# Slot copies issued from two queues, and gathers that start block by block

## The chip, the cores and the metric

The program runs on one core of one Trainium2 chip. The metric is the time of one execution on the device in microseconds. The engines are TensorE (PE in the profile, PEld its weight loads), VectorE (DVE), ScalarE (ACT), GpSimd (POOL) and SyncE (SP). A "q" behind a name is that engine's queue, from which DMAs are issued too.

## What is computed

One layer of graph attention over 12500 nodes of 128 features and 200000 edges, sorted by their target, with 4 heads of 32:

```python
h = relu(layernorm(x)) @ W_node.T          # (12500, 4, 32)
e = edge_attr @ W_edge.T                   # (200000, 4, 32)
att = leaky_relu(sum(concat(h[src], h[dst], e) * a, -1), 0.2)
m = maximum(segment_max(att, dst), 0)
ex = exp(att - m[dst])
denom = segment_sum(ex, dst) + (200000 - deg) * exp(-m)
out = x + segment_sum(ex / denom[dst] * h[src], dst)
```

## The kernel before

A **front** (stage one, to about 104 us) normalises and projects the nodes and writes a table to HBM with one row per node: 128 features and 4 scores of the source side, 528 bytes. It also makes small rows of integers on single partitions, from which the main loop reads its places and counts into registers: `place_row`, `ready_row` and `reuse_row` (lines 468 to 485 on VectorE, 562 on ScalarE).

The edges are cut into **tiles** of 128, 1563 of them, and the targets into 98 blocks of 128 nodes. A tile whose targets lie in more than one block of nodes is used once for each, so there are more **slots** than tiles: 1664 (`NS`). The **main loop** runs over 52 **groups** of 32 slots, each of two **halves** of 16, each of two **batches** of 8.

Three steps bring a slot's rows to VectorE:

- Pool **gathers** a tile (line 153): one indirect DMA fetches 128 rows of the table, by the tile's sources, into one of 32 places of a ring in SBUF. Gathers stand in **blocks** of 8 (`BLK`), 196 of them. Each of four semaphores (`s_g`, `READY` = 4) counts the landings of every fourth block. The first 16 gathers are issued in the front.
- SyncE **copies** slots from the ring into one of three halves (lines 783 to 803), 8 copies to a batch, 66 KB each.
- VectorE computes scores (`scores`, line 1108 on, its copies' wait at 1114 and the addition at 1116), running maxima, and the weighted rows (`weighted_rows`, 1209 to 1213); ScalarE computes the exponentials between them (1040, 1044). TensorE adds the slots of a half into the accumulators' shape (969, 972) and VectorE adds that to the accumulators (1248).

The order around the change is written out by hand, one program for each engine:

Pool (lines 885 to 894) goes through the blocks k in order. From k = 4 on it waits until block k-4 has landed and until the slots that use the same places of the ring have been copied; that count comes from a register, loaded for eight blocks at a time:

```python
pool.wait_ge(s_g[k % READY], 16 * BLK * (k // READY))
pool.wait_ge(s["copied"], reuse[i % 8])
for t in range(k * BLK, min((k + 1) * BLK, N_TILES)):
    gather(t)
```

SyncE's round for a group g is: flags, now and then edge rows, an edge load (1024 KB, line 818), a store of edge scores (823, once ScalarE has evacuated them), then twice a load of slot keys (512 KB, 808) and the copies of a half, 2g+3 and 2g+4. `copies` waits until VectorE has used up the buffer of the half (`vals`), loads the batch's registers, waits until the batch before has been copied, waits on all four semaphores of gathers, and issues 8 copies; then the second batch.

ScalarE's round is: evacuate edge scores (1020), the two exponentials (1040, 1044), the rescale factor (1050), evacuate the targets' scores (1024). It issues no DMA in the main loop.

VectorE's round is: scores of the group, which wait for its 32 slots to be copied (1114), maxima, the accumulators' additions of the half before, weighted rows of the first half, one-hot matrices, additions, weighted rows of the second half.

A last stage divides by the denominators and adds x.

Of the kernel before, what the change touches and what calls it, by code (L numbers as in the profile page):

```python
# [14 lines left out]
P = 128  # L15
# [3 lines left out]
NS = TB * P  # L19
# [17 lines left out]
READY = 4  # L37
# [12 lines left out]
def gat_kernel(nc, x, src, tiles, tile_ends, ea, w_node, w_edge, a, out):  # L50
# [12 lines left out]
    with ctx:  # L63
# [29 lines left out]
        block_row, place_row, ready_row, reuse_row = rows_i[0:1, :], rows_i[32:33, :], rows_i[64:65, 0:READY * (NS // BATCH)], rows_i[96:97, 0:NS // BLK]  # L93
# [63 lines left out]
        with ExitStack() as stage:  # L157
# [88 lines left out]
            with nc.Block() as block_:  # L246
# [73 lines left out]
                def _(dve):  # L320
# [147 lines left out]
                    link(V.tensor_scalar(ready_base[64:65, :], iota[64:65, 0:TB], -1.0, 512.0, ALU.add, ALU.mult))  # L468
                    ready = ready_row.rearrange("p (b q) -> p b q", q=READY)
                    dve.wait_ge(s_lag_ps, 1)  # L470
                    for n, (c0, c1) in enumerate(QUADS):
                        b0, b1 = c0 * P // BATCH, c1 * P // BATCH
                        V.tensor_tensor(ready[:, b0:b1, :], LAG_BANK[n][64:65, BATCH - 1:(c1 - c0) * P:BATCH].unsqueeze(2).broadcast_to((1, b1 - b0, READY)),
                                        iota[64:65, P + 32:P:-BLK].unsqueeze(1).broadcast_to((1, b1 - b0, READY)), ALU.add).then_inc(s_ready, 1)
                    dve.wait_ge(s_ready, NQ)
                    link(V.tensor_scalar(ready_row, ready_row, 5, 7, ALU.logical_shift_right, ALU.logical_shift_left))
# [8 lines left out]
                    link(V.tensor_scalar(reuse_row, reuse_row, 3, 7, ALU.logical_shift_right, ALU.logical_shift_left))  # L485
# [8 lines left out]
                def _(act):  # L494
# [63 lines left out]
                    def lag_rows_out():  # L558
                        act.wait_ge(s_lag_ps, 1)
                        for n, (c0, c1) in enumerate(QUADS):  # L560
                            S.copy(place_row[:, c0 * P:c1 * P], LAG_BANK[n][32:33, 0:(c1 - c0) * P]).then_inc(s_lag_row, 1)
                        S.copy(reuse_row, bank[4][96:97, 0:NS // BLK]).then_inc(s_lag_row, 1)
# [154 lines left out]
        s_copied = sem("x_copied_to_out")  # L717
# [10 lines left out]
        with ExitStack() as stage:  # L728
            def ssem(name):
# [8 lines left out]
                     "ex enm drop drop_diag drop_ps carry alpha scaled vals_h vals_ex vals sum_ps added copied").split()  # L738
# [16 lines left out]
            s_place = ssem("places_made")  # L755

# [23 lines left out]
            with nc.Block() as block:  # L780
                @block.sync
                def _(sp):
                    def copies(h, batches=range(GS // BATCH)):
# [4 lines left out]
                        for b in batches:  # L788
                            n = h * (GS // BATCH) + b
                            if n >= READY:  # L790
                                _, ready = nc.values_load_multi_w_load_instructions(
                                    ready_row[:, n * READY:(n + 1) * READY], engines=[mybir.EngineType.SP], min_val=16 * BLK, max_val=16 * BLK * -(-NB_TILES // READY))
                            else:
                                ready = [16 * BLK] * (n + 1)
                            _, places = nc.values_load_multi_w_load_instructions(
                                place_row[:, n * BATCH:(n + 1) * BATCH], engines=[mybir.EngineType.SP], min_val=0, max_val=RING - 1,
                                skip_runtime_bounds_check_because="the front masks the places with the ring's length less one")
                            if n:
                                sp.wait_ge(s["copied"], 16 * BATCH * n)
                            for q, landed in enumerate(ready):  # L800
                                sp.wait_ge(s_g[q], landed)
                            for j, place in enumerate(places):
                                sp.dma_start(halves[:, h % 3, b * BATCH + j, :], ring[:, ds(place, 1), :].rearrange("p o r -> p (o r)")).then_inc(s["copied"], 16)
# [30 lines left out]
                    def start(g):  # L834
                        load_keys(0)
                        load_keys(1)
                        for t in range(AHEAD):
                            if t < 4:
                                copies(t // 2, [t % 2])
# [10 lines left out]
                    def body(g, prev, nxt, second):  # L850
# [15 lines left out]
                        if g.n in COPY_AT:  # L866
                            n = COPY_AT.index(g.n)
                            sp.dma_start(out_g[n, :, :], x_out[n, :, :]).then_inc(s_copied, 16)
# [4 lines left out]
                    def finish(g):  # L873
                        sp.wait_ge(s["vals"], 2 * g.n)
                        sp.wait_ge(s["copied"], 16 * NS)
# [8 lines left out]
                def _(pool):  # L884
                    for k in range(FRONT // BLK, NB_TILES):
                        if k >= RING // BLK:
                            i = k - RING // BLK
                            if i % 8 == 0:
                                _, reuse = nc.values_load_multi_w_load_instructions(
                                    reuse_row[:, i + 1:i + 9], engines=[mybir.EngineType.Pool], min_val=16 * BATCH, max_val=16 * NS)  # L890
                            pool.wait_ge(s_g[k % READY], 16 * BLK * (k // READY))
                            pool.wait_ge(s["copied"], reuse[i % 8])
# [120 lines left out]
                def _(act):  # L1013
# [37 lines left out]

                    def start(g):
# [4 lines left out]
                        for t in range(2, AHEAD - 2):  # L1057
                            edge_scores_out(t)
                        turned_out(0)
                        for t in range(AHEAD - 2, AHEAD):  # L1060
                            edge_scores_out(t)
                        targets_out(g + 1)

                    def body(g, prev, nxt, second):
# [3 lines left out]
                        rescale_factor(g)  # L1068
                        if nxt and (g.n + 2) % CG == 0 and (g.n + 2) // CG < NCH:
# [3 lines left out]
                        if nxt and (g.n + 1) % CG == 0:  # L1073
                            turned_out((g.n + 1) // CG)

# [3 lines left out]
                def _(dve):  # L1079
# [29 lines left out]
                    def scores(g):  # L1109
# [4 lines left out]
                        dve.wait_ge(s["copied"], (g.n + 1) * (16 * G))  # L1114
# [179 lines left out]
        with ExitStack() as stage:  # L1294
# [13 lines left out]
            with nc.Block() as block:  # L1308
# [13 lines left out]
                def _(pool):  # L1322
                    pool.wait_ge(s_copied, 16 * ADDED)
# [85 lines left out]
```

## Time and profile before

| | |
|---|---|
| median of 3 runs | 2157.39 us (2156.13 to 2162.05) |
| the profiled execution | 2157.48 us |
| its span, first to last instruction | 2155.5 us |
| granted TensorE clock, mean | 0.724 of full speed |
| DMA queues: q1 (SyncE's) / q0 (Pool's) | 251.35 MB / 107.57 MB |

The span is what the page's shares refer to. An engine's busy time holds its instructions alone; for Pool a gather counts as long as its descriptors are made, not until its data has landed. "Idle before" is the time in which the engine stood still ahead of the instructions of a group, with what ended it; "issue" means that nothing which the profile shows was waited for. A DMA in the timeline is shown with the time that its issuing took.

### The profile page before, as it was taken

The page shows a single profiled execution, that of the slowest core. Times are in us where ns is not written, and L with a number is a line of the kernel's source. Part 1 is how long each engine was busy: PE and PEld are TensorE (multiplying, and loading weights), DVE is VectorE, ACT ScalarE, POOL GpSimd, SP SyncE. Part 2 cuts the span into 40 slices and gives each one's busy share as a digit, 9 for nine tenths or more (in the row PEclk, how much of TensorE's full clock was granted, in tenths as well). Part 3 has the DMA queues.
Part 4 walks back from the last instruction along what each step waited for, and adds up shares of the span by engine and source line. Part 5 has one row for each costly group of instructions (what it writes and reads, how often), then busy time and mean ns, then how long its engine had stood idle before and what let it go on. Part 6 is the DMA issues. An engine that isn't in the chain of part 4 may idle for free. (4 is left out here: it accounts for less than half of the span.)

```text
span 2155.5 us, 31212 instructions
## 1 busy us (share of the span) xinstructions
PE 1158.8 (54%) x7326; PEld 945.0 (44%) x7327; DVE 1523.9 (71%) x3585; ACT 171.3 (8%) x484; POOL 1554.1 (72%) x1632
## 2 busy tenths in 40 slices
PE   5654655455455555455555556555555655454542
PEld 4513544344344444353444445444444545444432
DVE  8717777666667776686667677676777777777778
ACT  4400000000000000000000000000000000000002
POOL 6577777777777777777777777777777777777730
PEclk9876777767667777687676776767776776767666
DMA  6576665555556665565565656565666666555544
GB/s 207 153 211 189 177 170 164 164 153 171 161 154 180 168 174 158 159 184 160 163 177 162 178 164 185 162 178 164 169 174 171 181 184 165 144 141 143 145 142 154
DMA packets 341323, 361.05 MB, mean 167 GB/s; under 512 B 58637, under 2 KB 290989, under 8 KB 334871
## 3 DMA queue, kind: packets, MB, share of 16 engines
q1 hardware_dynamic: 289959, 251.35, 36.6%
q0 software_dynamic: 50304, 107.57, 22.7%
q8 instruction: 64, 1.05, 0.2%
q14 instruction: 116, 0.95, 0.1%
q10 hardware_dynamic: 880, 0.13, 0.0%
HBM read 229.63 MB, written 18.57 MB: 115 GB/s over the span
## 5 line engine op out<-in xcount | busy, mean ns | idle before, releaser
L153 POOL DMA_INDIRECT gath<-node_table,src_i x1563 | 1508.8, 965 | 499.1 <-issue 489.4
L972 PEld LDWEIGHTS bank<-vals,onehot 128*128 128x128 f32 x3288 | 717.3, 284 | 22.2
L969 PE MATMUL bank<-block_1h,zero_b 128*128 128x411 bf16 x519 | 246.3, 475 | 879.2 <-DVE acc L1248 498.8
L972 PE MATMUL bank<-vals,onehot 128*128 128x137 f32 x3288 | 716.5, 379 | 0.0
L1248 DVE TENSOR_TENSOR acc<-acc,bank 128x411 f32 x622 | 333.1, 536 | 234.3 <-PE bank L972 116.4
L969 PEld LDWEIGHTS bank<-block_1h,zero_b 128*128 128x128 bf16 x519 | 63.7, 123 | 899.4 <-DVE acc L1248 506.0
L1091 DVE TENSOR_TENSOR onehot<-bank,rel_s 128x2048 f32<-128x2048 f32 x104 | 237.1, 2280 | 0.0
L1209 DVE TENSOR_TENSOR vals<-gath,bank 128x2048 f32<-128x2048 f32 (+1 forms) x103 | 234.3, 2275 | 0.2 <-ACT bank L1040 0.2
L1116 DVE TENSOR_TENSOR zs<-gath,te 128x128 f32<-128x128 f32 x52 | 19.9, 382 | 222.7 <-DMA gath<-gath 222.6
L923 PE MATMUL bank<-eattr,w_eatt 128*32 128x512 f32 x368 | 173.5, 615 | 2.9 <-DMA eattr<-edge_attr_in 1.6
L1097 DVE TENSOR_SCALAR onehot_t<-onehot_t,pcol 128x2048 bf16<-128x2048 bf16 x104 | 79.9, 768 | 52.4 <-DMA onehot_t<-slot_keys 52.4
L923 PEld LDWEIGHTS bank<-eattr,w_eatt 128*32 128x32 f32 x368 | 37.9, 113 | 104.8 <-issue 100.5
L1020 ACT COPY edge_out<-bank 32x512 f32<-32x512 f32 x49 | 28.2, 575 | 644.4 <-PE bank L923 629.6
L948 PEld LDWEIGHTS bank<-tgt_slot,onehot_t 128*128 128x128 bf16 x1664 | 56.9, 98 | 41.2 <-issue 36.0
L948 PE MATMUL bank<-tgt_slot,onehot_t 128*128 128x12 bf16 x1664 | 61.5, 183 | 2.2 <-DVE onehot_t L1097 2.2
L1143 DVE COPY chunk_max<-ends_t 4x64 f32<-4x64 f32 x208 | 53.9, 259 | 6.6
L1024 ACT CAST tgt_slot<-bank 128x384 bf16<-128x384 f32 x52 | 24.9, 479 | 409.9 <-PE bank L910 359.2
L1165 DVE COPY ends_back<-chunk_out 4x64 f32<-4x64 f32 x208 | 51.6, 248 | 4.9
L1040 ACT ACTIVATE bank<-arg 128x128 f32<-128x128 f32 x52 | 14.6, 281 | 506.0 <-DVE arg L1191 506.0
L1232 DVE TENSOR_TENSOR acc<-acc,alpha 128x136 f32 x52 | 15.9, 306 | 52.6 <-issue 52.6
L1326 POOL DMA_DIRECT2D out_dram<-gath x2 | 1.9, 934 | 60.2 <-DVE gath L1353 60.2
L291 POOL TENSOR_SCALAR gath<-gath,mv,st 128x128 f32<-128x128 f32 x39 | 30.8, 801 | 19.9 <-DVE st L345 19.8
(219 smaller groups left out, 1038.4 us busy)
## 6 DMA issues: line engine op xcount, KB each, us to landing
gath<-gath SPq DMA_DIRECT2D x1664, 66.0 KB
onehot_t<-slot_keys SPq DMA_DIRECT2D x104, 512.0 KB
eattr<-edge_attr_in SPq DMA_DIRECT2D x46, 1024.0 KB
gath<-node_table,src_i POOLq DMA_INDIRECT x1563
node_table<-onehot SPq DMA_DIRECT2D x14, 462.0 KB, 4.0
gath<-x_in SPq DMA_DIRECT2D x14, 448.0 KB, 4.7
edge_scores<-edge_out SPq DMA_DIRECT2D x49, 64.0 KB
gath<-edge_attr_in SPq DMA_DIRECT2D x3, 1024.0 KB, 6.5
```

The lines of the kernel that those rows point to most:

```text
L153: nc.gpsimd.indirect_dma_start(out=ring[:, t % RING, :], out_offset=None, in_=table, in_offset=bass.IndirectOffsetOnAxis(ap=src_i[:, t:t + ...
L291: last = pool.tensor_scalar(hn[g % 2][:, w, :], xg[g % XBUF][:, w, :], mv[:, g % DEEP, w, 0:1], rstd[:, g % DEEP, w:w + 1], ALU.subtract, ...
L923: last = T.matmul(ps_edge, w_eatt[:, c, :], eattr_of(t)[:, c, :], start=(c == 0), stop=(c == 3))
L948: last = T.matmul(ps_te[:, 3 * HEADS * slot:3 * HEADS * (slot + 1)], onehot_t[:, a, j, :], tgt_slot[:, :, slot], start=True, stop=True)
L969: T.matmul(into[:, 0:SPAN * ACC], zero_b[:, :], block_1h[:, 0:SPAN * ACC], start=True, stop=False)
L972: last = T.matmul(at, onehot[:, a, j, :], weighted(g, a)[:, j, :], start=not wide, stop=j == BATCHES[b][-1])
L1091: V.tensor_tensor(onehot[:, a, :, :], ps_iota.unsqueeze(1).broadcast_to((P, GS, P)), rel_s[:, ds(g.n * G + a * GS, GS)].unsqueeze(2).broad ...
L1097: V.tensor_scalar(onehot_t[:, a, :, :], onehot_t[:, a, :, :], pcol[:, 0:1], None, ALU.is_equal).then_inc(s["oht"], 1)
L1143: V.tensor_copy(chunk_max[:, :].rearrange("p (e x) -> p e x", e=2)[:, :, q:q + 4 * C - 3:4], ends_t[q * C:q * C + HEADS, :].rearrange("p ( ...
L1165: V.tensor_copy(ends_back[q * C:q * C + HEADS, :].rearrange("p (e c) -> p e c", e=2), chunk_out[:, :].rearrange("p (e x) -> p e x", e=2)[: ...
L1209: V.tensor_tensor(vh[:, :, :, 0:HD], halves[:, (2 * g.n + a) % 3, 0:count, 0:NODE_DIM].rearrange("p s (h c) -> p s h c", h=HEADS), ex.unsq ...
L1248: V.tensor_tensor(a_blk, a_blk, SUM_BANK[b % 3][:, 0:wide * ACC], ALU.add).then_inc(s["added"], 1)
```

## The change

Copies are issued from two queues. SyncE issues the first batch of each half and ScalarE the second, each with a semaphore of its own (`s_copied[0]`, `s_copied[1]`); a batch waits for the one before it on its own queue. The registers of a batch are loaded ahead of its waits. On ScalarE the copies of half 2g+3 stand behind the rescale factor of group g, those of half 2g+4 at the end of its round, ahead of the edge scores' evacuation and the exponentials of group g+1; at the start, its copies of halves 0, 1 and 2 stand among the evacuations.

The gathers have two semaphores in place of four, so each batch waits on two counts. Pool's block k, from k = 4 on, waits until block k-1 has landed and until the slots that use its places have been copied, now as two counts from registers, loaded for four blocks at a time. `reuse_row` is twice as long for that, `ready_row` half as long, with the shifts to match. The semaphore of the last stage's copies of x is renamed. The core of the diff:

```diff
-READY = 4
+READY = 2
...
-        ... reuse_row = ... rows_i[96:97, 0:NS // BLK]
+        ... reuse_row = ... rows_i[96:97, 0:2 * (NS // BLK)]
...
-                    link(V.tensor_scalar(reuse_row, reuse_row, 3, 7, ALU.logical_shift_right, ALU.logical_shift_left))
+                    reuse = reuse_row.rearrange("p (k q) -> p k q", q=2)
+                    link(V.tensor_scalar(reuse[:, :, 0], reuse[:, :, 0], float(BATCH), None, ALU.add))
+                    link(V.tensor_scalar(reuse_row, reuse_row, 4, 7, ALU.logical_shift_right, ALU.logical_shift_left))
+                    link(V.tensor_scalar(reuse[:, :, 1], reuse[:, :, 1], 16.0 * BATCH, None, ALU.max))
...
+            s_copied = [ssem(f"slots_copied{b}") for b in range(2)]
+
+            def slot_batch(h, b, engine):
+                n = 2 * h + b
+                if n >= READY:
+                    _, ready = nc.values_load_multi_w_load_instructions(ready_row[:, n * READY:(n + 1) * READY], engines=[engine], ...)
+                else:
+                    ready = [16 * BLK] * (n + 1)
+                _, places = nc.values_load_multi_w_load_instructions(place_row[:, n * BATCH:(n + 1) * BATCH], engines=[engine], ...)
+                return ready, places
+
+            def slot_copy(eng, h, b, j, place):
+                eng.dma_start(halves[:, h % 3, b * BATCH + j, :], ring[:, ds(place, 1), :].rearrange("p o r -> p (o r)")).then_inc(s_copied[b], 16)
...
                 def _(sp):
-                    def copies(h, batches=range(GS // BATCH)):
+                    def copies(h):
+                        ready, places = slot_batch(h, 0, mybir.EngineType.SP)
                         if h >= 3:
                             sp.wait_ge(s["vals"], h - 2)
                         elif h == 2:
                             sp.wait_ge(s["edge_ps"], AHEAD)
-                        for b in batches:
-                            n = h * (GS // BATCH) + b
-                            ...
-                            if n:
-                                sp.wait_ge(s["copied"], 16 * BATCH * n)
-                            for q, landed in enumerate(ready):
-                                sp.wait_ge(s_g[q], landed)
-                            for j, place in enumerate(places):
-                                sp.dma_start(halves[...], ring[...]).then_inc(s["copied"], 16)
+                        if h:
+                            sp.wait_ge(s_copied[0], 16 * BATCH * h)
+                        for q, landed in enumerate(ready):
+                            sp.wait_ge(s_g[q], landed)
+                        for j, place in enumerate(places):
+                            slot_copy(sp, h, 0, j, place)
...
                     for k in range(FRONT // BLK, NB_TILES):
                         if k >= RING // BLK:
                             i = k - RING // BLK
-                            if i % 8 == 0:
+                            if i % 4 == 0:
                                 _, reuse = nc.values_load_multi_w_load_instructions(
-                                    reuse_row[:, i + 1:i + 9], engines=[mybir.EngineType.Pool], ...)
+                                    reuse_row[:, 2 * (i + 1):2 * (i + 5)], engines=[mybir.EngineType.Pool], ...)
+                            pool.wait_ge(s_g[(k - 1) % READY], 16 * BLK * ((k - 1) // READY + 1))
+                            pool.wait_ge(s_copied[0], reuse[i % 4 * 2])
+                            pool.wait_ge(s_copied[1], reuse[i % 4 * 2 + 1])
+                        elif k >= READY:
                             pool.wait_ge(s_g[k % READY], 16 * BLK * (k // READY))
-                            pool.wait_ge(s["copied"], reuse[i % 8])
                         for t in range(k * BLK, min((k + 1) * BLK, N_TILES)):
                             gather(t)
...
+                    def copies(h):
+                        ready, places = slot_batch(h, 1, mybir.EngineType.Activation)
+                        if h >= 3:
+                            act.wait_ge(s["vals"], h - 2)
+                        elif h == 2:
+                            act.wait_ge(s["edge_ps"], AHEAD)
+                        if h:
+                            act.wait_ge(s_copied[1], 16 * BATCH * h)
+                        for q, landed in enumerate(ready):
+                            act.wait_ge(s_g[q], landed)
+                        for j, place in enumerate(places):
+                            slot_copy(act, h, 1, j, place)
...
                     def body(g, prev, nxt, second):
                         if g.n + AHEAD < NTG:
                             edge_scores_out(g.n + AHEAD)
                         exponentials(g)
                         rescale_factor(g)
+                        if 2 * g.n + 3 < 2 * NG:
+                            copies(2 * g.n + 3)
...
                         if nxt and (g.n + 1) % CG == 0:
                             turned_out((g.n + 1) // CG)
+                        if 2 * g.n + 4 < 2 * NG:
+                            copies(2 * g.n + 4)
...
-                        dve.wait_ge(s["copied"], (g.n + 1) * (16 * G))
+                        for b in range(2):
+                            dve.wait_ge(s_copied[b], (g.n + 1) * (16 * BATCH * 2))
```

## Rows read from the trace of the kernel before

**Rows 1.** Page: busy us (share) xinstructions; busy tenths in 40 slices
```profile
PE 1158.8 (54%) x7326; PEld 945.0 (44%) x7327; DVE 1523.9 (71%) x3585; ACT 171.3 (8%) x484; POOL 1554.1 (72%) x1632
...
DVE  8717777666667776686667677676777777777778
...
POOL 6577777777777777777777777777777777777730
```

**Rows 2.** Groups, Pool, 180 to 2070 us: xcount | busy, mean ns | idle before
```profile
L153 POOL DMA_INDIRECT gath<-node_table,src_i x1491 | 1437.6, 964 | 454.4 <-issue 451.9 <-DMA gath<-gath 2.4
```

**Rows 3.** Timeline of Pool, 164 to 172 us: start, us, instruction, idle before
```profile
165.16 1.02 POOL L153 DMA_INDIRECT gath<-node_table,src_i  x1 [0.30 <-issue]
170.15 0.94 POOL L153 DMA_INDIRECT gath<-node_table,src_i  x1 [3.96 <-DMA gath<-gath]
```

**Rows 4.** Waits of Pool: total us, times, longest us
```profile
POOL gath L153 <- DMA gath<-gath: 6.4, 9, 4.0
```

**Rows 5.** Waits of VectorE: total us, times, longest us
```profile
DVE zs L1116 <- DMA gath<-gath: 222.6, 50, 8.6
```

**Rows 6.** Timeline around a quiet landing: Pool, then SyncE
```profile
473.88 0.95 POOL L153 DMA_INDIRECT gath<-node_table,src_i  x1 [0.30 <-issue]
...
476.65 1.82 SPq L803 DMA_DIRECT2D gath<-gath  x3
```

**Rows 7.** The same with slot keys under way
```profile
504.36 0.94 POOL L153 DMA_INDIRECT gath<-node_table,src_i  x1 [0.30 <-issue]
...
503.08 0.59 SPq L808 DMA_DIRECT2D onehot_t<-slot_keys  x1
508.27 1.18 SPq L803 DMA_DIRECT2D gath<-gath  x2
```

**Rows 8.** Page, DMA issues: xcount, KB each
```profile
onehot_t<-slot_keys SPq DMA_DIRECT2D x104, 512.0 KB
...
eattr<-edge_attr_in SPq DMA_DIRECT2D x46, 1024.0 KB
```

**Rows 9.** The same with an edge load and slot keys under way
```profile
1033.10 0.94 POOL L153 DMA_INDIRECT gath<-node_table,src_i  x1 [0.30 <-issue]
...
1031.82 0.42 SPq L818 DMA_DIRECT2D eattr<-edge_attr_in  x1
...
1032.78 0.43 SPq L808 DMA_DIRECT2D onehot_t<-slot_keys  x1
1039.08 1.82 SPq L803 DMA_DIRECT2D gath<-gath  x3
```

**Rows 10.** Timeline of SyncE: one batch of copies, and two in a row
```profile
105.87 5.15 SPq L803 DMA_DIRECT2D gath<-gath  x8
...
1016.65 14.12 SPq L803 DMA_DIRECT2D gath<-gath  x16
```

**Rows 11.** Timeline of all engines behind the border of the stages
```profile
104.11 0.82 SPq L808 DMA_DIRECT2D onehot_t<-slot_keys  x2
...
104.78 0.94 POOL L153 DMA_INDIRECT gath<-node_table,src_i  x1 [3.24 <-POOLq L246]
```

**Rows 12.** Timeline, 26.8 to 27.6 us: a Pool instruction behind VectorE
```profile
27.09 0.19 DVE L345 RECIPROCAL st<-st 128x7 f32<-128x7 f32 x1
...
27.38 0.80 POOL L291 TENSOR_SCALAR gath<-gath,mv,st 128x128 f32<-128x128 f32 x1 [1.09 <-DVE st L345]
```

**Rows 13.** Timeline of the end: Pool, SyncE, VectorE
```profile
2071.11 0.94 POOL L153 DMA_INDIRECT gath<-node_table,src_i  x1 [0.30 <-issue]
...
2078.91 13.93 SPq L803 DMA_DIRECT2D gath<-gath  x16
...
2094.26 0.38 DVE L1116 TENSOR_TENSOR zs<-gath,te 128x128 f32<-128x128 f32 x1 [3.60 <-DMA gath<-gath]
```

**Rows 14.** Busy by stretch: PE, PEld, DVE, ACT, POOL, PEclk, DMA share, GB/s
```profile
1000.00:1200.00 200.00, 111.34 (x668) 90.64 (x669) 141.23 (x312) 10.49 (x30) 152.15 (x158) 0.70 0.60 168
```

**Rows 15.** Register loads of Pool's queue: duration ns min/median/max, first, last start
```profile
L889 POOLq TENSOR_LOAD <-rows_i x24: 1830/2043/2272, 111.7 to 1982.9; - x24
```

More of the change, by code:

```diff
@@ L737, in gat_kernel @@
                      "fcont mfwd mbase mrun cfirst ends_back cols keys keys_t same first_eq last_eq from_first rm1 from_last mx m arg_t arg "
-                     "ex enm drop drop_diag drop_ps carry alpha scaled vals_h vals_ex vals sum_ps added copied").split()
+                     "ex enm drop drop_diag drop_ps carry alpha scaled vals_h vals_ex vals sum_ps added").split()
             s = {n: ssem(n) for n in names}
@@ L755, in gat_kernel @@
             s_place = ssem("places_made")
+            s_copied = [ssem(f"slots_copied{b}") for b in range(2)]
+            def slot_batch(h, b, engine):
+                n = 2 * h + b
+                if n >= READY:
+                    _, ready = nc.values_load_multi_w_load_instructions(
+                        ready_row[:, n * READY:(n + 1) * READY], engines=[engine], min_val=16 * BLK, max_val=16 * BLK * -(-NB_TILES // READY))
+                else:
+                    ready = [16 * BLK] * (n + 1)
+                _, places = nc.values_load_multi_w_load_instructions(
+                    place_row[:, n * BATCH:(n + 1) * BATCH], engines=[engine], min_val=0, max_val=RING - 1,
+                    skip_runtime_bounds_check_because="the front masks the places with the ring's length less one")
+                return ready, places
+            def slot_copy(eng, h, b, j, place):
+                eng.dma_start(halves[:, h % 3, b * BATCH + j, :], ring[:, ds(place, 1), :].rearrange("p o r -> p (o r)")).then_inc(s_copied[b], 16)
             def weighted(g, a):
@@ L1058, in start @@
                             edge_scores_out(t)
+                        copies(0)
                         turned_out(0)
@@ L1062, in start @@
                         targets_out(g + 1)
+                        copies(1)
+                        copies(2)
                     def body(g, prev, nxt, second):
@@ L1113, in scores @@
                         dve.wait_ge(s["te"], g.n + 1)
-                        dve.wait_ge(s["copied"], (g.n + 1) * (16 * G))
+                        for b in range(2):
+                            dve.wait_ge(s_copied[b], (g.n + 1) * (16 * BATCH * 2))
                         pair = (halves[:, 0:2, :, :], halves[:, 2::-2, :, :], halves[:, 1:3, :, :])[g.n % 3]
```

33 lines of the change are left out of this document (12 added, 21 removed).

## The prediction

> **What bounds the kernel now.** I read the page's busy table and slices first, then the groups of instructions on Pool inside the main loop, then Pool's waits, then single stretches of the timeline for the time between a gather's end and its landing.
>
> The busy table alone names nobody: VectorE is busy 71% of the span and Pool 72% [rows 1]. The slices decide: Pool stands at 7 in every slice of the main loop, without a dip, while VectorE moves between 6 and 8. A 7 is all that Pool can show here, because its 1491 gathers between 180 and 2070 us took 964 ns each and 454.4 us of idle time stand before them, 451.9 of it "issue", that is, waiting for nothing that the profile shows [rows 2]. That is 0.30 us per gather, the same constant gap that stands before nearly every single one in the timeline [rows 3]. So a gather costs (1437.6 + 454.4) / 1491 = 1.269 us, and in that stretch all but 2.4 us of Pool's time is this cadence. Over the whole run Pool waited 6.4 us for copies, 4.0 of them in one wait [rows 4]. The kernel is bound by Pool issuing 1563 gathers in a row, and a block of eight costs 10.15 us.
>
> What looks like a second bound is a consequence: VectorE waits 222.6 us for copied slots [rows 5], and the copies stand behind Pool. A wait costs VectorE nothing and Pool its full length.
>
> **The change part by part.**
>
> Pool's wait for the preceding block. Before, block k waited for block k-4, which had landed some 30 us earlier, so the wait cost nothing. Now the first gather of block k, for k from 4 to 195, waits until all eight gathers of block k-1 have landed. That is 192 waits, each on the binding engine. Queued behind it are the seven other gathers of the block; behind them stand SyncE's and ScalarE's copies, VectorE's scores and everything after. Nothing hides it. Its price is the time from the end of the last gather on Pool to the landing, plus the time in which Pool starts again, less the 0.30 us gap that already stands there.
>
> The landing is not a row by itself, but SyncE's copies show it, since they start when it has come. In a quiet stretch the last gather of a block ended at 473.88 + 0.95 = 474.83 and SyncE's copies began at 476.65, 1.82 us later [rows 6]. With one load of slot keys (512 KB) issued 2.2 us before the end, it was 508.27 - 505.30 = 2.97 [rows 7, 8]. With an edge load (1024 KB) and keys issued 2.2 and 1.3 us before the end, it was 1039.08 - 1034.04 = 5.04 [rows 8, 9]. A group of 32 slots has one edge load and two key loads (104 of them in 52 groups [rows 8]) over some four blocks, so the pattern of before averages (5.04 + 2.97 + 2 x 1.82) / 4 = 2.91 us. These bursts fall late in a block because SyncE first issues sixteen copies in 14.12 us [rows 10]. With eight copies, 5.15 us [rows 10], the bursts go out some 6 us after a landing, 4 us before the end of the next block, and more of them is over by then. I take 2.2 us, nearer to the quiet row, with 1.82 and 2.91 as ends.
>
> Pool's restart: after the border of the stages the first gather began at 104.78, SyncE's first DMA at 104.11, so Pool needs up to 0.67 us more than SyncE [rows 11]. The lower end is none: a computing instruction on Pool began 0.10 us after the VectorE instruction that it waited for (27.09 + 0.19 to 27.38) [rows 12]. I take 0.35, the middle of the two, since the first row is the same instruction and the second the same kind of wait. The stall is 2.2 + 0.35 - 0.30 = 2.25 us, and 192 of them cost **+432 us**.
>
> The Trainium skill has a rule that would make this cheaper: by "Perfetto Trace Analysis", section "DMA Instruction — SWDGE (GPSIMD)", such an instruction is decoded and pushed into a wait queue before its semaphores are looked at. By that rule the restart would be near its lower end and the sum 192 x 0.35 = 67 us less, 2509, which is the low end of the forecast's own stretch below; no row here has a gather waiting in this way.
>
> Copies split in two. A batch costs its queue 5.15 us of issuing either way [rows 10], and 16 copies per group of four batches move from SyncE to ScalarE, which is busy 8% [rows 1]. In the main loop this is off the path; its cover is Pool's cadence. It is worth something at the end. The last gather ended at 2072.05, SyncE issued the last sixteen copies from 2078.91 in 13.93 us, and VectorE's scores began at 2094.26 [rows 13]. Two queues of eight save 13.93 - 5.15 = 8.8 us there: **-9 us**, between 0 (if the half's buffer comes free as much later) and -15 (scores 1.82 + 5.15 us after the last gather's end). At the start, Pool's single wait of 4.0 us for copies [rows 3] falls away, since Pool arrives there later: **-4 us**.
>
> The Trainium skill, "DMA: Bandwidth & Descriptors", section "Issuing engines are not separate DMA queues", says that issuing from several engines saves only the sequencer's time, which is usually small beside the transfer. By that rule the end would gain about nothing and the sum be 9 us higher; the rows here have the issuing of a batch longer than a quiet landing.
>
> ScalarE's new waits. Behind its copies stand, in order, the edge scores' evacuation, the exponentials and the rescale factor; VectorE waits for the exponentials and SyncE for the edge scores. So the exponentials of a group now wait for the first half of the next group to land. VectorE is busy 141.23 of 200 us [rows 14], 27 us of a group's 38; with ScalarE's 5.15 us of copies and a landing before it, that is some 35 us if nothing overlapped, against the 47 us (30 tiles at 1.269 + 3.76 stalls of 2.25) that Pool will need. The cost is nothing, the cover 12 us a group.
>
> Register loads: Pool loads its eight values every fourth block instead of every eighth, some 2.04 us each time [rows 15], while its queue is eight gathers long; on SyncE and ScalarE they stand ahead of a wait. The cost is nothing, the cover the gathers' 10 us. The front's row operations on one partition shrink and grow by less than 1 us in all, off Pool's path.
>
> **The sum.** The profiled execution took 2157.48 us (span 2155.5, the rest around it), the median of the three runs 2157.39, so one stands for the other. 2157.5 + 432 - 9 - 4 = 2576 us.
>
> **The rivals.**
>
> *Quiet landings only.* The bursts move out of the way of the landings and Pool restarts at once: 1.82 - 0.30 = 1.52 us, 292 in all, **2437 us**. For it: two of four landings are quiet now, and the restart's lower end. Against: 4 us before the end of a block is a narrow margin for 1.5 MB.
>
> *Bursts stay on the landings.* Two queues now copy at once, and the loads keep step with the blocks: 2.91 + 0.67 - 0.30 = 3.28 us, 630 in all, **2774 us**. For it: the loads are tied to the landings through SyncE's order. Against: SyncE reaches them 8 us earlier in the block.
>
> *ScalarE becomes the bound.* Its in-order copies hold the exponentials back until VectorE's round is longer than Pool's. It decides once a round passes 47 us; at 52, 50 groups cost 250 us more, **2826 us**. Against: the 12 us of cover.
>
> *Not slower.* The wait is met before Pool reaches it, so that only the gains are left: 2157.5 - 13 = **2144 us**. Its place is the 0.30 us gap between gathers, and it decides where a landing follows the eighth gather's end by less than that. Against it: the shortest of the three landings is 1.82 us [rows 6, 7, 9]. The change failing to do what it says comes to the same time; the count in the wait is that of block k-1 itself.
>
> **How the numbers follow.** Forecast 0.62 (stalls of 1.9 to 2.57 us, 2509 to 2638), quiet 0.13, bursts 0.14, ScalarE 0.08, not slower 0.03. The range of 8 in 10 takes in the forecast and most of the two neighbours: 2460 to 2760. A measurement of this kernel can tell about 0.3%, 6.5 us, from no change; all cases but the last lie far above it: slower 0.97, same 0.01, faster 0.02.
>
> **What would show it.** Right: some 192 gaps of 2 to 2.8 us before gathers on Pool, one in eight, released by gathers, the other seven still 0.30; Pool at 6 in the slices; VectorE's share down to about 60%, with more waiting for copies. Wrong: gaps of 1.5 or over 3 us (landing mis-sized), VectorE waiting for the exponentials (ScalarE the bound), or Pool still at 7.

## The result, and the profile after

The changed kernel takes **2529.44 us** (median of 8 runs, 2521.68 to 2533.93) against 2157.13 for the kernel before in the same series (2154.31 to 2162.05): ratio 1.1724, 95% interval 1.1708 to 1.174. The profiled execution took 2530.45 us, its span is 2528.7, so 373.2 us longer than before.

The page of the kernel after: busy us (share) xinstructions, then tenths in 40 slices.

```profile
PE 1238.6 (49%) x7326; PEld 988.7 (39%) x7327; DVE 1513.6 (60%) x3587; ACT 163.5 (6%) x484; POOL 1549.0 (61%) x1632
...
DVE  8535556555547456565565575566566476565768
...
POOL 6546666666666666666666666666666666666640
```

The work is the same, 1549.0 us on Pool against 1554.1 [rows 1], and the span is longer. Pool is at 6 in every slice of the loop where it was at 7: the time is lost evenly. What it stood still for is in two views, the groups of Pool's instructions from 180 to 2400 us (xcount | busy, mean ns | idle before) and, over the whole run, Pool's waits (total us, times, longest):

```profile
L153 POOL DMA_INDIRECT gath<-node_table,src_i x1475 | 1417.8, 961 | 804.6 <-issue 389.1 <-DMA gath<-node_table,src_i 385.9 <-DMA gath<-gath 29.5
```

```profile
POOL gath L153 <- issue: 430.9, 1343, 17.8
POOL gath L153 <- DMA gath<-node_table,src_i: 404.0, 181, 4.9
...
POOL gath L153 <- DMA gath<-gath: 42.5, 38, 12.9
```

Ahead of the gathers stood 454.4 us of idle time in 1491 [rows 2], nearly all of it the constant 0.30 us; now it is 804.6 in 1475, and the new part has a releaser, the gathers' own landing. 404.0 / 181 = **2.23 us** is the mean of one such wait. The 38 waits put down to copies are one of 12.9 us at the start and small ones; some are an ordinary gap of 0.30 or a landing that the profile names by another event.

Two block borders in the timeline of the kernel after (start, us, instruction, [idle before <-releaser]):

```profile
1032.11 1.27 POOL L153 DMA_INDIRECT gath<-node_table,src_i  x1 [0.30 <-issue]
...
1035.21 5.05 SPq L774 DMA_DIRECT2D gath<-gath  x8
1035.29 0.94 POOL L153 DMA_INDIRECT gath<-node_table,src_i  x1 [1.91 <-DMA gath<-node_table,src_i]
...
1036.54 0.94 POOL L153 DMA_INDIRECT gath<-node_table,src_i  x1 [0.31 <-issue]
...
1040.30 0.59 SPq L818 DMA_DIRECT2D onehot_t<-slot_keys  x1
...
1044.10 0.94 POOL L153 DMA_INDIRECT gath<-node_table,src_i  x1 [0.30 <-issue]
...
1048.79 5.46 ACTq L774 DMA_DIRECT2D gath<-gath  x8
1048.80 5.08 SPq L774 DMA_DIRECT2D gath<-gath  x8
1048.82 0.94 POOL L153 DMA_INDIRECT gath<-node_table,src_i  x1 [3.77 <-DMA gath<-node_table,src_i]
```

The eighth gather of a block ends at 1032.11 + 1.27 = 1033.38, SyncE's copies start at 1035.21 and Pool at 1035.29: a landing of 1.83 us by the measure of [rows 6], and Pool 0.08 us behind SyncE. At the next border the landing takes 1048.80 - 1045.04 = 3.76 us, with a load of keys issued 4.7 us before its start, and Pool is 0.02 us behind. Pool restarts practically with the copies. So it does along the whole run: at 73 of the 191 borders from block 5 on SyncE's copies begin within 0.3 us of Pool's gather, at 100 ScalarE's do, and Pool is 0.04 and 0.05 us behind them in the mean.

**Where the 373 us are.** The two kinds of waits last 404.0 + 42.5 = 446.5 us in 219 places. Less the 0.30 us that stands before a gather anyway, 65.7, that is 380.8; the same for before is 6.4 - 9 x 0.30 = 3.7 [rows 4]. The gathers themselves are 5 us shorter in all (1554.1 against 1549.0 us of Pool). After the last gather the kernel needs 3 us less (below): 380.8 - 3.7 - 5.1 - 3 = 369, and the span grew by 373.2. The 4 us between them are about what 13 gaps before the second gather of a block hold over the 0.30 us (experiment 1).

**The start** went the other way than forecast. The timeline around the 33rd gather (block 4):

```profile
121.89 5.04 SPq L774 DMA_DIRECT2D gath<-gath  x8
...
128.15 0.57 ACT L1034 COPY edge_out<-bank 32x512 f32<-32x512 f32 x1 [3.73 <-PE bank L937]
...
129.37 5.48 ACTq L774 DMA_DIRECT2D gath<-gath  x8
...
139.60 0.94 POOL L153 DMA_INDIRECT gath<-node_table,src_i  x1 [12.95 <-DMA gath<-gath]
```

ScalarE's first eight copies stand behind its evacuations of edge scores, which wait for TensorE, and Pool's count of copies on that queue is at least 128 from block 4 on (the `max` in the front). So Pool stands 12.95 us until copies issued at 129.37 have landed. Before, its one such wait was 3.96 us [rows 3].

**The end**: ScalarE's copies, Pool's last gather, the exponentials, the last sixteen copies, the scores.

```profile
2444.85 5.09 ACTq L774 DMA_DIRECT2D gath<-gath  x8
...
2447.36 0.94 POOL L153 DMA_INDIRECT gath<-node_table,src_i  x1 [0.30 <-issue]
2449.98 0.28 ACT L1054 ACTIVATE bank<-arg 128x128 f32<-128x128 f32 x1 [22.93 <-DMA gath<-gath]
...
2450.29 2.29 DVE L1244 TENSOR_TENSOR vals<-gath,bank 128x2048 f32<-128x2048 f32 x1 [6.64 <-ACT bank L1054]
...
2453.01 6.81 ACTq L774 DMA_DIRECT2D gath<-gath  x8
2453.02 6.44 SPq L774 DMA_DIRECT2D gath<-gath  x8
...
2467.38 0.39 DVE L1151 TENSOR_TENSOR zs<-gath,te 128x128 f32<-128x128 f32 x1
```

From the last gather's end (2448.30) to the scores it is 19.1 us; before it was 22.2 [rows 13]. The copies are issued in 6.8 us in place of 13.93, but they start 4.7 us after the last gather's end, behind the weighted rows of the half before. These had waited 6.64 us for the exponentials, and the exponentials stood on ScalarE behind its eight copies of 2444.85. Nor do the scores wait for the copies any more: no idle time stands before 2467.38, where it was 3.60 us [rows 13]. From 2450.29 on VectorE worked with some 1.5 us of idle time in all, so its own work, begun late, came last. Measured to the end of the span, it is 80.4 us from the last gather's end against 83.4.

The other engines' waits after (total us, times, longest) show the same order of ScalarE's program in the main loop:

```profile
DVE vals L1244 <- ACT bank L1054: 220.2, 32, 8.8
...
DVE zs L1151 <- DMA gath<-gath: 211.1, 35, 9.8
...
ACT edge_out L1034 <- DMA gath<-gath: 547.4, 26, 24.6
```

VectorE now waits 220.2 us for exponentials, and for copies about as long as before (211.1 against 222.6 [rows 5]). ScalarE's evacuations stand behind waits for landings of copies. None of this is Pool's, whose waits are listed above.

### The profile page after: what moved, and what is told of

Same layout as the page of the kernel before. It is cut to its first block and busy times, and to the rows that moved or that the text cites. A ratio compares the mean times of both kernels' runs of the same rounds, so it can differ in the third digit from the quotient of the medians.

```text
span 2528.7 us, 30814 instructions
## 1 busy us (share of the span) xinstructions
PE 1238.6 (49%) x7326; PEld 988.7 (39%) x7327; DVE 1513.6 (60%) x3587; ACT 163.5 (6%) x484; POOL 1549.0 (61%) x1632
## 5 line engine op out<-in xcount | busy, mean ns | idle before, releaser
L986 PEld LDWEIGHTS bank<-vals,onehot 128*128 128x128 f32 x3288 | 731.4, 289 | 23.6
L986 PE MATMUL bank<-vals,onehot 128*128 128x137 f32 x3288 | 729.3, 384 | 0.0
L1244 DVE TENSOR_TENSOR vals<-gath,bank 128x2048 f32<-128x2048 f32 (+1 forms) x103 | 234.5, 2277 | 220.4 <-ACT bank L1054 220.2
L937 PE MATMUL bank<-eattr,w_eatt 128*32 128x512 f32 x368 | 211.9, 730 | 90.7 <-ACT tgt_slot L1038 84.0
L1151 DVE TENSOR_TENSOR zs<-gath,te 128x128 f32<-128x128 f32 x52 | 19.8, 381 | 211.7 <-DMA gath<-gath 211.1
L937 PEld LDWEIGHTS bank<-eattr,w_eatt 128*32 128x32 f32 x368 | 44.3, 132 | 225.4 <-issue 135.4
L947 PE MATMUL bank<-sel_f,edge_s 128*128 128x128 f32 x200 | 47.0, 429 | 161.1 <-ACT tgt_slot L1038 135.5
L947 PEld LDWEIGHTS bank<-sel_f,edge_s 128*128 128x128 f32 x200 | 43.4, 329 | 162.4 <-ACT tgt_slot L1038 136.6
L1178 DVE COPY chunk_max<-ends_t 4x64 f32<-4x64 f32 x208 | 46.8, 225 | 6.6
```

Source lines behind the costliest of these rows:

```text
L937: last = T.matmul(ps_edge, w_eatt[:, c, :], eattr_of(t)[:, c, :], start=(c == 0), stop=(c == 3))
L947: last = T.matmul(ps_turned[:, h, :], edge_s[:, k % 2, h, :], sel_f[:, k - c + 1, :], start=(k == max(c - 1, 0)), stop=(k == c))
L986: last = T.matmul(at, onehot[:, a, j, :], weighted(g, a)[:, j, :], start=not wide, stop=j == BATCHES[b][-1])
L1178: V.tensor_copy(chunk_max[:, :].rearrange("p (e x) -> p e x", e=2)[:, :, q:q + 4 * C - 3:4], ends_t[q * C:q * C + HEADS, :].rearrange("p ( ...
L1244: V.tensor_tensor(vh[:, :, :, 0:HD], halves[:, (2 * g.n + a) % 3, 0:count, 0:NODE_DIM].rearrange("p s (h c) -> p s h c", h=HEADS), ex.unsq ...
```

## Experiments

The theory: Pool's wait for block k-1 is the cost, one landing exposed for each block; the split of the copies costs only what it does at the start. The rivals: the split or ScalarE's order of work carries part of it; or bursts of loads on the landings set its size. "after" is the changed kernel, "before" the one before; ratios are to before, with their 95% intervals. Experiments 1 to 4, 5 to 8 and 9 to 11 were run in three series, each beside runs of before (medians 2159.20, 2158.52 and 2158.26 us).

**1. After, with Pool waiting for block k-2.**

```diff
-  pool.wait_ge(s_g[(k - 1) % READY], 16 * BLK * ((k - 1) // READY + 1))
+  pool.wait_ge(s_g[k % READY], 16 * BLK * (k // READY))
```

> The changed kernel with one count altered: Pool's block k waits for block k-2 instead of k-1; copies stay on two queues. Theory: the exposed landing is the loss. Pool's idle time before gathers is 880.6 us in the changed kernel and 499.1 before, 381.5 more; the block two back has landed about 8 us before Pool asks, so this idle time goes and some 12 us of waiting at the start stays: 2155 to 2175 us, gaps of 0.30 before nearly all gathers. Rival: ScalarE's copies make VectorE's round longer than Pool's, hidden so far behind Pool's stalls (VectorE waits 220.2 us for the exponentials, nothing before): then the time stays over 2200 us, Pool waits for copies, and VectorE still waits for the exponentials.

Measured: 2208.91 us, ratio 1.0243 (1.0218 to 1.0268). The first rows of Pool's waits, and the timeline at one place:

```profile
POOL gath L153 <- issue: 524.9, 1528, 17.4
...
POOL gath L153 <- DMA gath<-gath: 21.6, 34, 11.6
```

```profile
696.56 0.94 POOL L153 DMA_INDIRECT gath<-node_table,src_i  x1 [0.30 <-issue]
...
699.56 0.94 POOL L153 DMA_INDIRECT gath<-node_table,src_i  x1 [2.06 <-issue]
```

and a row of after, at another of these places:

```profile
458.48 0.94 POOL L153 DMA_INDIRECT gath<-node_table,src_i  x1 [0.64 <-issue]
```

The waits on landings are gone, all 181 of them, and 320 of the 372 us with them. But 50 us over before are left, more than the theory had: 12 at the start as in after, and some 40 in 13 gaps of 2.1 to 5.8 us that the profile puts down to no releaser, each before the second gather of a block, 14 blocks apart (the row at 699.56 is one). The trace also records when the gathers' semaphores were raised: each of the 13 gaps ends 1.80 or 1.81 us after the last landing of block k-1. So at these places Pool's start follows the landing of the block before, though its program waits there for k-2. In after the same 13 gathers have gaps of 0.49 to 0.64 us, which end 1.83 to 1.85 us behind that landing (the row at 458.48). Experiments 7 and 9 take that up.

**2. Before, with the wait alone** (copies all on SyncE, four counts).

```diff
-  pool.wait_ge(s_g[k % READY], 16 * BLK * (k // READY))
+  pool.wait_ge(s_g[(k - 1) % READY], 16 * BLK * ((k - 1) // READY + 1))
```

> The kernel before with Pool's wait alone: block k waits until block k-1 has landed; four semaphores and all copies on SyncE as before. Theory: the wait alone costs as much as the whole change or somewhat more, because SyncE issues its loads later in a block: 2157 + 192 x (1.92 to 2.5) = 2526 to 2637 us. If splitting the copies had moved the bursts away from the landings as the prediction says, the stalls here are longer than in the changed kernel (over 2.2 us in the mean before a block) and the time is at the upper half; if it did not matter, the time is 2510 to 2540. Rival, that the split itself costs part of the 372 us: under 2480.

Measured: 2547.72 us (2546.04 and 2549.39), ratio 1.18 (1.1777 to 1.1824).

```profile
POOL gath L153 <- DMA gath<-node_table,src_i: 421.8, 175, 6.1
```

The wait alone makes the kernel slower by 388 us, more than the whole change. A stall is 421.8 / 175 = 2.41 us here, 0.18 longer than in after, and the longest 6.1 in place of 4.9. So beside this wait the split gives back 18 us: shorter stalls, 192 x 0.18 = 35, less the start.

**3. After, with the wait twice in a block**: the fifth gather also waits, for the first four of its block.

```diff
   for t in range(k * BLK, min((k + 1) * BLK, N_TILES)):
+      if t % BLK == BLK // 2 and k >= RING // BLK:
+          pool.wait_ge(s_g[k % READY], 16 * (BLK * (k // READY) + BLK // 2))
       gather(t)
```

> The changed kernel with twice the dose: Pool waits for the landing of what it has issued after every fourth gather instead of every eighth, 384 waits in place of 192. Theory: another 192 stalls of 1.6 to 1.95 us: 2529 + 305 to 375 = 2834 to 2904 us. Rival, that a wait costs less when fewer gathers are under way (that the landing grows with a backlog of eight): the added stalls under 1.3 us, below 2780.

Measured in one execution: 2802.13 us, 273 above after. Pool's waits:

```profile
POOL gath L153 <- DMA gath<-node_table,src_i: 479.9, 240, 4.8
...
POOL gath L153 <- DMA gath<-gath: 306.1, 143, 11.9
```

192 further waits cost 273 us, 1.42 each. Over both rows a stall is (479.9 + 306.1) / 383 = 2.05 us, shorter than with one wait a block. The cost follows the number of exposed landings, below the expected 2834: the price of a stall isn't constant, it was 0.18 us less behind four gathers than behind eight. Why it is less isn't shown.

**4. After, with the wait for block k-1 ahead of the fifth gather of block k**, and for k-2 ahead of the first.

```diff
-  pool.wait_ge(s_g[(k - 1) % READY], 16 * BLK * ((k - 1) // READY + 1))
+  pool.wait_ge(s_g[k % READY], 16 * BLK * (k // READY))
...
+      if t % BLK == BLK // 2 and k >= RING // BLK:
+          pool.wait_ge(s_g[(k - 1) % READY], 16 * BLK * ((k - 1) // READY + 1))
       gather(t)
```

> The changed kernel with the same 192 waits for block k-1, put ahead of the fifth gather of block k instead of the first, 5 us later; ahead of the first stands a wait for block k-2. Theory: only the exposed part of a landing costs; four gathers take 5.0 us and landings last 1.6 to 4.6 us, so nearly all are over: 2155 to 2180 us. Rival, that the waiting instruction itself costs (Pool starts a gather late after any wait, up to 0.67 us as I took from the border of the stages): 192 x 0.2 to 0.4 us more, 2195 to 2240.

Measured: 2210.42 us, ratio 1.0235 (1.0218 to 1.0252), the time of experiment 1, over the theory's 2180 by the same 13 gaps, here of 2.2 to 5.6 us.

```profile
POOL gath L153 <- DMA gath<-node_table,src_i: 0.8, 1, 0.8
```

One wait on a landing is left. The same 192 waits with the same counts, half a block later, cost nothing more: it isn't the wait instruction or its place in the queue that costs, but the part of a landing that is still to come.

**5. After, with the loads beside the loop cut to a few columns.**

```diff
+  wide = GS * P if h < 2 else P
-  sp.dma_start(onehot_t[...], slot_keys[...])
+  sp.dma_start(onehot_t[...][:, 0:wide], slot_keys[...][..., 0:wide])
...
+  wide = 16 * P if t <= AHEAD else P
-  sp.dma_start(eattr_of(t)..., ea[t * P:(t + 1) * P, :])
+  sp.dma_start(eattr_of(t)...[:, 0:wide], ea[t * P:(t + 1) * P, 0:wide])
```

> The kernel after with the loads that run beside the main loop cut down: edge loads from the one after the preloaded ones and key loads from the third on move 128 columns of each row instead of 2048 and 4096. It leaves out most of the edge attributes and slot keys, so its output is not the reference's; the instructions and waits are the same. Theory (part of each stall of the kernel after is the gathers' bytes queueing behind these loads): the landings become quiet ones everywhere, a stall falls from some 2.0 us to 1.5 or 1.6 us, and 192 x 0.45 = 85 us go: 2430 to 2465 us. Rival (the stall is the latency of a landing alone, the loads are out of its way already): 2515 to 2530 us.

Measured: 2493.76 us, ratio 1.1549 (1.1532 to 1.1567).

```profile
POOL gath L153 <- DMA gath<-node_table,src_i: 370.7, 183, 4.0
```

Neither expectation holds. A stall falls from 2.23 to 370.7 / 183 = 2.03 us, and 192 x 0.20 = 38 us are the difference to after (1.1724 - 1.1549 of 2157). The loads do lengthen landings, by half of what was expected; what makes the rest longer than the shortest ones of 1.8 us, with the loads nearly gone, stays open.

**6. After, with ScalarE's first eight copies ahead of its edge scores.**

```diff
   def start(g):
       cast_sel(0)
+      copies(0)
       ...
       for t in range(2, AHEAD - 2):
           edge_scores_out(t)
-      copies(0)
       turned_out(0)
```

> The kernel after with ScalarE's first eight copies issued right after its first cast, ahead of the edge scores that they stand behind in the kernel after. Theory (the 12.95 us that Pool waits ahead of its 33rd gather come from these copies alone): that wait falls to a landing's 1 to 3 us and the time by 9 to 12 us, to 2517 to 2521 us. Rival (the time is given back later, as VectorE and the other engines catch up): within 3 us of the kernel after, 2526 to 2532 us.

Measured: 2522.76 us, ratio 1.1688 (1.1671 to 1.1704), 7 to 8 us below after, between the two expectations.

```profile
POOL gath L153 <- DMA gath<-gath: 33.5, 30, 7.1
```

The wait of 12.9 us is gone and another of 7.1 us has come, at the 57th gather, for ScalarE's next copies. The order of ScalarE's first copies is the cause of most of the start's loss, and moving eight of them doesn't give all of it back.

**7. The split alone**: after, with four counts and Pool waiting for block k-4 again.

```diff
-READY = 2
+READY = 4
...
-  pool.wait_ge(s_g[(k - 1) % READY], 16 * BLK * ((k - 1) // READY + 1))
+  pool.wait_ge(s_g[k % READY], 16 * BLK * (k // READY))
```

> The kernel after with Pool's wait as it was before (block k waits for block k-4, four ready counts again); the copies stay split over SyncE and ScalarE. Theory (the split costs only the start's 12 us, and the wait is all the rest; the 41 us in 13 gaps that were left with a wait for block k-2 need Pool to run closer than that behind its landings): 2160 to 2172 us. Rival (those gaps belong to the split or to Pool's changed program of waits and loads): 2200 to 2212 us.

Measured: 2173.48 us, ratio 1.0067 (1.0052 to 1.0083), just outside the theory's range. The timeline at the start, and Pool's group from 180 to 2085 us:

```profile
131.30 5.19 ACTq L774 DMA_DIRECT2D gath<-gath  x8
...
139.50 0.94 POOL L153 DMA_INDIRECT gath<-node_table,src_i  x1 [13.31 <-DMA gath<-gath]
```

```profile
L153 POOL DMA_INDIRECT gath<-node_table,src_i x1499 | 1447.0, 965 | 459.5 <-issue 450.6 <-DMA gath<-gath 8.8
```

In the loop a gather has 459.5 / 1499 = 0.307 us of idle time, 0.305 before [rows 2]: there the split costs next to nothing. In the profiled execution Pool is 13.0 us behind before at its 33rd gather and 9.8 at its 65th, as the wait of 3.96 us [rows 3] falls away; it loses another 4 on the 1500 gathers that follow. From the last gather's end to the end of the span it is 86.0 us, 2.6 more than before. The 13 gaps of experiment 1 are gone.

**8. The split alone, with ScalarE's first copies early** (the edits of 6 and 7 together).

> The split alone, with ScalarE's first eight copies ahead of its edge scores. Theory (the start's wait goes, the end keeps its 3 us): 2150 to 2158 us, at best even with or 3 to 6 us below the kernel before. Rival (the split costs something in the main loop, ScalarE's or VectorE's waits reaching Pool): 2165 us or more.

Measured: 2167.22 us, ratio 1.0035 (1.0021 to 1.0049): the rival's time. Its reason, waits in the loop that reach Pool, isn't seen. The timeline at the 57th gather and at the end:

```profile
153.79 14.21 ACTq L774 DMA_DIRECT2D gath<-gath  x16
...
163.07 0.94 POOL L153 DMA_INDIRECT gath<-node_table,src_i  x1 [7.32 <-DMA gath<-gath]
...
2079.20 0.94 POOL L153 DMA_INDIRECT gath<-node_table,src_i  x1 [0.30 <-issue]
...
2080.83 5.09 ACTq L774 DMA_DIRECT2D gath<-gath  x8
...
2081.40 0.31 DVE L1226 STREAM_TRANSPOSE arg<-arg_t 128x128 f32<-128x128 f32 x1
...
2085.97 0.28 ACT L1054 ACTIVATE bank<-arg 128x128 f32<-128x128 f32 x1 [21.07 <-DMA gath<-gath]
```

The start's second wait is that of experiment 6, 7.32 us. At the end the exponentials' input is complete at 2081.71, and ScalarE begins them at 2085.97, once it has issued eight copies: 4.3 us late. Before, they began 0.04 us behind their input (2067.24 to 2067.28). What the second queue saves in issuing, ScalarE's order takes away. The span is 12.2 us longer than before: 3 at the start, 4 behind the last gather, and 5 spread over the loop, where gathers that waited for copies stood no longer than their usual 0.30 us; what those 5 are isn't shown.

**9. The split alone, with Pool waiting for block k-2**, four counts.

```diff
-  pool.wait_ge(s_g[k % READY], 16 * BLK * (k // READY))
+  pool.wait_ge(s_g[(k - 2) % READY], 16 * BLK * ((k - 2) // READY + 1))
```

> The split alone (four ready counts), with Pool waiting for block k-2 instead of k-4. Theory (the 13 gaps that were left with a wait for block k-2 and two ready counts come from how near behind the landing Pool runs): they are back, and the time is 2205 to 2215 us. Rival (they come from two counts that alternate blocks share): they stay away, 2168 to 2178 us as with the split alone.

Measured: 2172.38 us, ratio 1.0064 (1.0048 to 1.0079): the time of experiment 7, and against the theory. Pool's group from 180 to 2085 us:

```profile
L153 POOL DMA_INDIRECT gath<-node_table,src_i x1497 | 1444.9, 965 | 459.9 <-issue 450.4 <-DMA gath<-gath 9.4
```

With four counts the same wait has none of the 13 gaps, so running two blocks behind its landings isn't enough to bring them about, and the 37 us between experiments 1 and 9 go with the number of counts. That sharing a count between every second block is the cause isn't shown: with two counts Pool's program also waits ahead of blocks 2 and 3, which it doesn't with four, and gaps before the same 13 gathers in after and in experiments 1, 3, 4, 5 and 6 point to places in that program. Why Pool's start follows block k-1 just there is open.

**10. The same with block k-3.**

> The same with a wait for block k-3, which has landed some 18 us before. Theory (only a landing within about a block of the wait can hold Pool): 2168 to 2178 us, no gaps. Rival (the cost falls off step by step with the distance): 2180 to 2200 us, with gaps of a smaller size at regular places.

Measured: 2172.71 us, ratio 1.0071 (1.0055 to 1.0088). Waiting for k-2, k-3 or k-4 is all one with four counts. The cost is a step between k-1 and k-2, not a slope.

**11. Experiment 8, with ScalarE's copies behind the exponentials.**

```diff
   for t in range(2, AHEAD - 2):
       edge_scores_out(t)
+  copies(1)
   turned_out(0)
   ...
-  copies(1)
-  copies(2)
 ...
   rescale_factor(g)
-  copies(2 * g.n + 3)
+  copies(2 * g.n + 2)
   ...
-  copies(2 * g.n + 4)
+  copies(2 * g.n + 3)
```

> The split alone with ScalarE's second eight copies also moved up (ahead of the transposed targets) and, in the loop, both of its batches issued behind the exponentials of the group before instead of one ahead of them. Theory (what the split still costs is 5 us of Pool's wait at its 57th gather and 4 us at the end, where the exponentials stand behind eight copies): both go, 2152 to 2159 us, even with the kernel before or up to 6 us below. Rival (the copies are then late for VectorE, or Pool waits for them in the main loop): 2170 us or more.

Measured: 2168.96 us, ratio 1.0043 (1.0028 to 1.0058), the same as experiment 8 and 1 us short of the rival's 2170. Pool's waits and VectorE's:

```profile
POOL gath L153 <- DMA gath<-gath: 35.9, 58, 5.9
```

```profile
DVE zs L1150 <- DMA gath<-gath: 233.5, 49, 12.7
```

The exponentials are in time now, and from the last gather's end to the end of the span it is 79.9 us, 3.5 less than before. But Pool waits 35.9 us for copies, in 58 places, most of them the usual 0.30 us and five of 1.1 to 5.9, and VectorE 233.5 against 59.1 in experiment 8: the copies are late instead, as the rival had it. No version of the split was faster than the kernel before.

## Why the prediction was right, and where it missed

Direction and size came out: 2529 us in the range from 2460 to 2760 and in the forecast's own stretch, 47 us below the 2576. Part of that is luck: the misses have both signs, some -63 us on the stalls and +19 at the two ends, and the sum came nearer than its largest term.

- *Pool binds, and each of 192 waits costs its full length.* Shown: without the wait's exposure (experiments 1, 4, 9, 10) the time is back near before, with the wait alone (2) it is all there, and with twice as many waits (3) 273 us more.
- *The landing of 2.2 us.* By SyncE's start it is 2.23 less Pool's 0.02 to 0.08, so 2.15 to 2.21. The mean was right; its working was not. The loads explain 0.20 us of it (experiment 5), where the prediction gave them all of the 0.38 above the quiet row. And the shorter batches did little of the step from 2.91 to 2.2: with sixteen-copy batches on one queue a stall was 2.41 us (experiment 2), so the split is worth 0.18.
- *The restart of 0.35 us* is the step that failed. Pool was 0.02 and 0.08 us behind the copies in the two rows shown, and 0.04 to 0.05 in the mean. The prediction took the middle between two far rows; the nearer one in kind, Pool behind VectorE's semaphore at 0.10 [rows 12], was the right one, while at the border of the stages [rows 11] the profile names Pool's own queue as the releaser and no landing. 192 x 0.30 = 58 us, more than the whole miss. The stall is thus 2.23 - 0.30 = 1.93 us, not 2.25.
- By the rule of the Trainium skill ("Perfetto Trace Analysis", section "DMA Instruction — SWDGE (GPSIMD)"), that a gather sits decoded in a wait queue, the sum was 2509. The trace agrees with a restart of next to nothing (0.02 to 0.08 us), and the 20 us between that sum and the measured time are the start and the end.
- *The start, -4 us*, was +9: the wait of 3.96 us went as forecast, but one of 12.95 came. The prediction weighed ScalarE's order only in the loop. ScalarE's first copies stand behind its evacuations, and the count that Pool reads for that queue can't be below one batch. Experiments 6 and 7 show this place.
- *The end, -9 us*, was -3: issuing did get shorter by 7 us, yet the copies' buffer came free later, the lower end that was named (0), and in the end the scores waited for VectorE's own work and not for copies. Both come from ScalarE's copies ahead of the exponentials. Experiment 8 shows them 4.3 us late, experiment 7 that the split by itself gains nothing there, and experiment 11, with the exponentials in time, an end 3.5 us shorter than before where experiment 7's is 2.6 longer.
- The Trainium skill ("DMA: Bandwidth & Descriptors", section "Issuing engines are not separate DMA queues") would have had about nothing at the end. The gain is near that, but not because issuing is short: sixteen copies took 13.93 us to issue, and the scores began 1.42 us behind that [rows 13]. The gain was lost to ScalarE's order.
- *ScalarE's waits cost nothing in the loop.* Right: the cadence of experiment 7 is that of before within 1%. But the cover was smaller than 12 us at both ends of the loop, where Pool or VectorE has no queue of work to live on.
- The sum of the misses: -58 for the restart, -5 for the landing and one stall less, +13 at the start, +6 at the end: 2576 - 44 = 2532, against 2530.45 in the profiled execution.
- The signs: VectorE's share fell to 60% as forecast, but not through more waiting for copies (211.1 us, 222.6 before). It waits 220.2 us for the exponentials, which was named as the sign that ScalarE is the bound. That sign misleads: with the split alone (experiment 7) the time is within 1% of before, so ScalarE isn't the bound.
- The rivals: quiet landings would have been 2437; even without most of the loads the time was 2494. Bursts were no worse than forecast, ScalarE didn't become the bound, and no landing was met before Pool reached its wait.

## What to carry to other kernels

A wait on one's own last DMA turns its latency into a bubble as often as it stands there, on the engine that binds; one block further back the same wait was free here, with four counts, so look for the distance at which the landing is over, before costing the wait instruction. When DMAs are moved to a second engine, walk through that engine's order at the first and the last round too: in the middle a queue of work hides it, at the ends nothing does. And where two rows bound a price, take the one that is of the same kind of release, not their middle.

## What the runs showed of the hardware

- A gather that waits starts within 0.02 to 0.08 us of the copies that wait for the same landing, on three queues at once (1048.79, 1048.80, 1048.82).
- A landing isn't a constant: 2.41 us to the restart with sixteen-copy batches on one queue, 2.23 with them split, 2.03 with the loads cut down, 2.05 with a wait after every four gathers.
- A gap that the profile puts down to "issue" can follow a landing all the same: with two semaphores for the gathers the second gather of every 14th block starts 1.80 us after the last landing of the block before, 13 gaps of 2.1 to 5.8 us in all, though Pool waits there for two blocks back only (experiment 1); with four there are none of them (experiment 9). The cause is open.
